# Queries and keys of attention as two fp32r parts in halves of the array, instead of three bf16 parts

## The edit

q and k are split into two parts of type fp32r (one subtraction for each unit instead of three operations), and three pairs of parts make a stack of 48 partitions. Even heads lie in partitions 0 to 63, odd heads in 64 to 127. The maximum goes into two rows instead of three. Cross-attention keys are padded to 78 columns, and a maximum item there holds two heads times two query tiles of one half. The maximum items of self-attention alternate between the halves, one PSUM bank for each, three banks in rotation, as before.

```diff
-STACK = 96
-QPART = (0, 0, 1, 1, 0, 2)
-KPART = (0, 1, 0, 1, 2, 0)
+LP = L + 1
+HALF = 64
+STACK = 48
+QPART = (0, 0, 1)
+KPART = (0, 1, 0)
...
+def chunk(c):
+
+    qt, c = divmod(c, 8)
+    pair, c = divmod(c, 4)
+    kc, par = divmod(c, 2)
+    return qt, 2 * pair + par, kc
...
+        def queries(a, gi, j, rows, first, count):
+
+            p = HALF * (j % 2)
+            return q_ring[gi % a.ring][p:p + rows, j // 2, first:first + count]
...
-                                mm = pe.matmul(ps[:, bank, :], q_ring[slot][0:STACK, j, qt * P:(qt + 1) * P],
-                                               keys(a, gi, j, kc * CH, CH)[0:STACK],
-                                               start=True, stop=True)
+                                for c in range(first, first + count):
+                                    qt, j, kc = chunk(c)
+                                    mm = pe.matmul(ps[:, bank + c - first, :], queries(a, gi, j, STACK, qt * P, P),
+                                                   keys(a, gi, j, STACK, kc * CH, CH), start=True, stop=True)
...
-                            mm = pe.matmul(ps[:, 2 * pr + j % 2, :],
-                                           keys(a, gi, j, kt * P, P)[0:STACK + 3],
-                                           q_ring[slot][0:STACK + 3, j, qc * CH:(qc + 1) * CH],
+                            mm = pe.matmul(ps[0:a.krows, 2 * pr + j % 2, :],
+                                           keys(a, gi, j, STACK + 2, kt * P, a.krows),
+                                           queries(a, gi, j, STACK + 2, qc * CH, CH),
                                            start=True, stop=True)
...
-                    vlink(dve, dve.tensor_tensor(r, full, pt[:, 0, 0:w], ALU.subtract))
-                    vlink(dve, dve.tensor_copy(pt[:, 1, 0:w], r))
-                    dve.tensor_tensor(pt[:, 2, 0:w], r, pt[:, 1, 0:w], ALU.subtract).then_inc(s["split"], 1)
+                    dve.tensor_tensor(pt[:, 1, 0:w].bitcast(F32R), full, pt[:, 0, 0:w], ALU.subtract)\
+                       .then_inc(s["split"], 1)
```

More of the change, by code:

```diff
@@ L17 @@
 BF16 = mybir.dt.bfloat16
+F32R = mybir.dt.float32r
 U32 = mybir.dt.uint32
@@ L48 @@
 PARTS = 4
+CHUNKS = 64
 class Stage:
@@ L65, in __init__, with cross_items, self_items @@
         self.kch = 1 if self.cross else keys // CH
+        self.items = self.cross_items() if self.cross else self.self_items()
+        self.per_group = 8 if self.cross else CHUNKS
+        self.m_end = {}
+        for n, it in enumerate(self.items):
+            if it[0] == "m":
+                self.m_end[it[1]] = n
+        self.weight = [0]
+        for it in self.items:
+            self.weight.append(self.weight[-1] + (it[3] if it[0] == "m" else 1))
+        self.before = []
+        seen = {}
+        for n, it in enumerate(self.items):
+            self.before.append(seen.get(it[-1]))
+            seen[it[-1]] = n
+    def cross_items(self):
         items, late = [], []
         for gi in range(B * G):
[L69 to L77, removed]
+            for c in range(8):
+                items.append(["m", gi, c, 1, 0])
+                if c == 2 and late:
+                    items.append(late.pop())
+            late.append(["t", gi, 0, 0, 0])
         items.append(late.pop())
[L79 to L83, removed]
         for n, it in enumerate(items):
[L85 to L91, removed]
+            it[-1] = 5 + n % 3
+        return [tuple(it) for it in items]
+    def self_items(self):
+        items, late = [], []
+        for gi in range(B * G):
+            for c in range(CHUNKS):
+                items.append(["m", gi, c, 1, 0])
+                if c == 2 and late:
+                    items.append(late.pop())
+            late.append(["t", gi, 0, 0, 0])
+        items.append(late.pop())
+        for n, it in enumerate(items):
+            it[-1] = 5 + n % 3
+        return [tuple(it) for it in items]
     def lead(self, step, quarter=4):
@@ L96, in lead @@
         first = 3 * per - 1 if self.cross else per + 17
-        return min(len(self.items), first + ((4 * step + quarter) * per) // (4 * self.steps))
+        ahead = first + ((4 * step + quarter) * per) // (4 * self.steps)
+        return sum(w <= ahead for w in self.weight[1:])
+def chunk(c):
[3 more added lines that the diff above has]
+    return qt, 2 * pair + par, kc
 SELF0 = Stage("self0", S, ternary=True, quant=True, index=0)
@@ L117, in pool_marks @@
 def pool_marks(a):
[L119 removed]
+    return 7 if a.index < 2 else 14
 def weight_loads(a):
@@ L140, in step_counts @@
         used = len(range(i, groups, a.ring)) if i < a.ring else 0
-        c[f"ldq{i}"], c[f"rl{i}"] = 16 * 6 * used, 16 * 3 * used
-        c[f"ldk{i}"] = 16 * 6 * (i == 0) if a.cross else 16 * 6 * used
+        c[f"ldq{i}"], c[f"rl{i}"] = 16 * 6 * used, 16 * 4 * used
+        c[f"ldk{i}"] = 16 * 12 * (i == 0) if a.cross else 16 * 6 * used
     for n in ("otp", "ocx", "ctp", "cev", "yp", "yev"):
@@ L182, in decoder_kernel, with stack @@
         AW = 36864
+        arena_at = nc.sbuf_base
         arena = sb("arena", [P, AW])
+        def stack(name, n):
+            return nc.alloc_sbuf_tensor_at(name, [P, 2, S], F32R, offset=arena_at + n * 2 * S * 4)
         top = [0]
@@ L211, in decoder_kernel @@
         top[0] = 0
-        q_stack = [cut(4 * S // 2, BF16).rearrange("p (j n) -> p j n", j=4) for _ in range(3)]
-        k_stack = [cut(4 * S // 2, BF16).rearrange("p (j n) -> p j n", j=4) for _ in range(3)]
+        q_stack = [stack(f"q_stack{i}", i) for i in range(3)]
+        k_stack = [stack(f"k_stack{i}", 3 + i) for i in range(3)]
+        cut(6 * 2 * S)
         va = cut(NT * VROW).rearrange("p (t n) -> p t n", t=NT)
@@ L216, in decoder_kernel @@
         proj = [cut(CH) for _ in range(2)]
[L217 to L220, removed]
+        rest = [probs[1][:, i, :] for i in range(2)]
+        roped = [probs[1][:, 2 + i, :] for i in range(2)]
+        parts = [cut(2 * CH).rearrange("p (s n) -> p s n", s=2) for _ in range(PARTS)]
+        mx_raw = cut(CHUNKS)
         mx = cut(2 * 32).rearrange("p (k n) -> p k n", k=2)
-        row_rest = cut(P)
-        row_parts = cut(2 * 3 * P // 2, BF16).rearrange("p (a s n) -> p a s n", a=2, s=3)
+        row_parts = cut(2 * 2 * P).rearrange("p (a s n) -> p a s n", a=2, s=2)
         rec = [cut(H) for _ in range(2)]
@@ L312, in dram @@
             return nc.dram_tensor(name, shape, dt, kind="Internal").ap()
-        q_parts = [dram(f"q_parts{a.index}", [3, D, N], BF16) for a in ATTN]
-        k_parts = [dram(f"k_parts{a.index}", [3, D, B * a.keys], BF16) for a in ATTN]
+        q_parts = [dram(f"q_parts{a.index}", [2, D, N]) for a in ATTN]
+        k_parts = [dram(f"k_parts{a.index}", [2, D, B * a.keys]) for a in ATTN]
         x_d = dram("x_d", [N, D])
@@ L357, in decoder_kernel, with keys @@
             base = {n: v + step_counts(a)[n] for n, v in base.items()}
-        def keys(a, gi, j, first, count):
+        def keys(a, gi, j, rows, first, count):
+            p = HALF * (j % 2)
             if a.cross:
                 b, g = divmod(gi, G)
-                at = (4 * g + j) * B * L + b * L + first
-                return keys_flat[:, at:at + count]
-            return k_stack[gi % a.ring][:, j, first:first + count]
+                at = (2 * g + j // 2) * B * LP + b * LP + first
+                return keys_flat[p:p + rows, at:at + count]
+            return k_stack[gi % a.ring][p:p + rows, j // 2, first:first + count]
+        def queries(a, gi, j, rows, first, count):
+            p = HALF * (j % 2)
+            return q_ring[gi % a.ring][p:p + rows, j // 2, first:first + count]
         def scalar_done(eng, n):
@@ L439, in max_items @@
                         gi = it[1]
-                        if n >= 3:
-                            pe.wait_ge(s["mfree"], o["mfree"] + n - 2)
-                        bank = 5 + n % 3
+                        bank = it[-1]
+                        if a.before[n] is not None:
+                            pe.wait_ge(s["mfree"], o["mfree"] + a.before[n] + 1)
                         if it[0] == "t":
@@ L450, in max_items @@
                         else:
-                            _, _, qt, j, kc = it
+                            _, _, first, count, _ = it
                             slot = gi % a.ring
-                            if a.m_end.get(gi - 1, -1) < n and (qt, j, kc) == (0, 0, 0):
+                            if first == 0:
                                 pe.wait_ge(s[f"ldq{slot}"], o[f"ldq{slot}"] + 16 * 6 * (gi // a.ring + 1))
                                 kslot, kuse = (0, 1) if a.cross else (slot, gi // a.ring + 1)
-                                pe.wait_ge(s[f"ldk{kslot}"], o[f"ldk{kslot}"] + 16 * 6 * kuse)
+                                pe.wait_ge(s[f"ldk{kslot}"], o[f"ldk{kslot}"] + 16 * (12 if a.cross else 6) * kuse)
                             if a.cross:
[L459 to L462, removed]
-                            else:
```

(75 more changed lines are left out.)

33 lines of the change are left out of this document (16 added, 17 removed).

## What the kernel has to compute

```python
q = proj(Wq, bq)                      # (B, 16, 1024, 16)
k = proj(Wk, bk)                      # 1024 keys, or 77 in cross-attention
v = proj(Wv, bv)
att = jnp.einsum('bhtd,bhsd->bhts', q, k) / jnp.sqrt(jnp.asarray(Dh, x.dtype))
att = jax.nn.softmax(att, axis=-1)
y = jnp.einsum('bhts,bhsd->bhtd', att, v)
```

## Baseline

| What | Value |
|---|---|
| median time | 2137.55 us |
| span of the profiled execution | 2135.7 us |
| TensorE busy | 1818.8 us, 85% |
| VectorE busy | 1159.7 us, 54% |
| ScalarE busy | 853.3 us, 40% |
| window 240 to 570 us (steps of the first self-attention) | TensorE 292.87, VectorE 257.08, ScalarE 206.07 us busy, clock 0.95 |
| window 1010 to 1350 us (steps of the second) | TensorE 332.42, VectorE 307.51, ScalarE 206.71 us busy, clock 0.97 |
| window 1350 to 1440 us | TensorE 83.18, VectorE 40.01, ScalarE 59.34 us busy, clock 1.00 |
| cross-attention maxima on TensorE (L460) | 512 matmuls, 40.2 us busy |

### Its profile

How to read it: one execution, slowest core, us unless ns; L and a number is a source line. 1 busy time by engine, 2 the same in 40 slices (tenths; PEclk the granted TensorE clock), 3 DMA queues, 4 the chain that set the end, 5 groups by cost and what they waited for, 6 DMA issues and landing times.

```text
span 2135.7 us, 22338 instructions
## 1 busy us (share of the span) xinstructions
PE 1818.8 (85%) x8516; PEld 868.1 (41%) x8516; DVE 1159.7 (54%) x2389; ACT 853.3 (40%) x1103; POOL 130.7 (6%) x159
## 2 busy tenths in 40 slices
PE   2689999999368569556899999986778999999999
PEld 1232233224134558522322332243264444456666
DVE  6698888854855401178988898545471000000133
ACT  1317776775235112122177767753721211211221
POOL 2000000000011010242000000000100000000000
PEclk7899999999669679878899999997987999999999
DMA  4813222200180335117022222009513010000000
GB/s 139 181 26 70 31 31 31 31 1 1 45 153 18 109 114 193 45 54 168 15 31 31 31 31 31 1 1 223 90 29 118 0 40 0 0 1 0 1 20 20
DMA packets 93130, 115.16 MB, mean 54 GB/s; under 512 B 15863, under 2 KB 69563, under 8 KB 92896
## 3 DMA queue, kind: packets, MB, share of 16 engines
q1 hardware_dynamic: 87888, 107.25, 23.4%
q0 software_dynamic: 5136, 6.49, 1.1%
HBM read 81.58 MB, written 31.93 MB: 53 GB/s over the span
## 4 chain that ended last, share of the span: by engine, by line
PE 69%; DVE 16%; ACT 5%; issue 4%; DMA 4%; POOL 1%; SPq 1%; POOLq 0%; ACTq 0%; DVEq 0%
PE ps L517 12%; PE ps L537 11%; PE ps L464 10%; PE ps L677 8%; PE ps L690 5%; DVE arena L982 4%; ACT arena L837 3%; PE ps L637 3%; PE ps L648 3%; PE ps L701 3%; PE ps L735 3%; PE ps L714 3%; PE ps L387 2%; PE ps L476 2%; PE ps L680 1%
## 5 line engine op out<-in xcount | busy, mean ns | idle before, releaser
L837 ACT ACTIVATE arena<-ps 128x1024 f32<-128x1024 f32 (+1 forms) x576 | 559.5, 1022 | 324.1 <-PE ps L537 322.8
L982 DVE TENSOR_REDUCE arena<-ps 128x1 f32<-128x512 f32 x1024 | 636.6, 681 | 66.6 <-PE ps L464 65.3
L464 PE MATMUL ps<-arena 96*128 96x512 bf16 x1024 | 361.4, 392 | 45.6 <-DVE arena L982 23.4
L537 PE MATMUL ps<-arena 99*128 99x512 bf16 x1152 | 348.0, 387 | 8.6 <-DMA arena<-arena 4.9
L517 PE MATMUL ps<-arena 128*32 128x512 f32 x2304 | 308.3, 607 | 3.8 <-ACT norm L829 2.5
L464 PEld LDWEIGHTS ps<-arena 96*128 96x128 bf16 x1024 | 83.4, 97 | 329.5 <-DVE arena L982 250.7
L877 ACT ACTIVATE arena<-ps,arena 128x512 f32<-128x512 f32 x96 | 66.0, 687 | 306.1 <-PE ps L680 306.1
L677 PE MATMUL ps<-norm,arena 128*128 128x512 f32 x384 | 183.0, 598 | 1.5 <-ACT arena L868 1.5
L537 PEld LDWEIGHTS ps<-arena 99*128 99x128 bf16 x1152 | 104.9, 99 | 172.3 <-ACT arena L837 56.5
L1247 DVE COPY arena<-ps 128x512 f32<-128x512 f32 x16 | 11.1, 691 | 248.5 <-PE ps L692 248.5
L387 PE MATMUL ps<-ident,norm 128*128 128x128 f32 x192 | 44.0, 398 | 109.4 <-DVE norm L924 108.8
(11 more groups left out here) (188 smaller groups left out, 1910.4 us busy)
## 6 DMA issues: line engine op xcount, KB each, us to landing
arena<-q_parts SPq DMA_DIRECT2D x192, 128.0 KB, 6.0
arena<-in_moe_w SPq DMA_DIRECT2D x16, 1024.0 KB, 7.8
q_parts<-arena SPq DMA_DIRECT2D x32, 384.0 KB, 7.3
arena<-k_parts SPq DMA_DIRECT2D x96, 128.0 KB, 7.2
k_parts<-arena SPq DMA_DIRECT2D x16, 384.0 KB, 3.4
arena<-in_fff_w SPq DMA_DIRECT2D x6, 1024.0 KB, 7.6
x<-in_x SPq DMA_DIRECT2D x4, 512.0 KB, 5.6
disp_d<-arena POOLq DMA_DIRECT2D x1, 2048.0 KB, 9.6
```

The costliest lines, as they stand in the source:

```text
L464: mm = pe.matmul(ps[:, bank, :], q_ring[slot][0:STACK, j, qt * P:(qt + 1) * P], keys(a, gi, j, kc * CH, CH)[0:STACK], start=True, stop=True)
L537: mm = pe.matmul(ps[:, 2 * pr + j % 2, :], keys(a, gi, j, kt * P, P)[0:STACK + 3], q_ring[slot][0:STACK + 3, j, qc * CH:(qc + 1) * CH], st ...
L837: act.activation(probs[n % 2][0:a.krows, 2 * pr:2 * pr + 2, :], ps[0:a.krows, 2 * pr:2 * pr + 2, :], ACT.Exp, scale=scale)\
L982: ins = dve.tensor_reduce(mx_raw[:, kc, j * 8 + qt:j * 8 + qt + 1], ps[:, bank, :], AX.X, ALU.max)
```

## Measured

Run time went up by 0.78%.

The changed kernel took 2151.53 us (median of 4, 2143.43 to 2154.61), against 2134.92 us for the kernel before in the same comparison: a ratio of 1.0078, 95% interval 1.0059 to 1.0097. It became 0.8% slower. The profiled executions span 2152.8 and 2135.7 us, 17.1 us apart. The mean clock granted to TensorE over the whole span is 0.876 in the changed kernel and 0.922 in the kernel before.

A forecast was written before the change was run, and what follows sets the result against it. TensorE was taken to bound self-attention steps with maxima, VectorE close behind, and VectorE most projections. 2137 - 38 - 35 + 10 was stated as 2054, with friction 2062 us; range 2015 to 2150 us in 8 of 10 cases.

The forecast's parts named there:

- 2137 - 38 - 35 + 10: Whole kernel: start time less self-attention step and projection gains, plus cross-attention loss; stated as 2054 us.
- 8.1 matmuls of 0.21 us with 1.0 us of value products: Self-attention steps with row maxima: TensorE's work before the change, put at 2.8 us a step.
- a column of fp32r: Scores in self-attention steps: if it costs what a bf16 column does, they save 0.4 us of TensorE.
- The feared two passes: Self-attention steps: fp32r columns take two passes, maxima do not overlap; 0.9 us more per step, near 2290 us; slower 0.18.
- The self-attention steps: Steps with maxima fall to VectorE's 2.6 us; 108 in each of two stages give 43 us, 38 with three banks.
- The projections: The split loses a cast and a subtraction, 1.1 us for each of 52 units; VectorE mostly sets pace: about 35 us.
- a loss of 10 us: Cross stages: 512 products of only 78 columns now load fp32r weights, 10 us lost.

## Looking back

### Why the prediction was wrong

The main cause of the outcome is TensorE's clock. The forecast was 2062 us, 75 us below the kernel before, and the changed kernel took 2151.5 us, 0.8% more than before. The change turned matmuls over 96 rows of the array into matmuls over 48, which lie in one half of the rows (half height), and in four stretches of the kernel the granted clock fell from between 0.85 and 0.96 to between 0.52 and 0.59. The value-projection stretches of the two self-attentions (from the last projection of q and k to the first step, with the maxima that run early) grew by 22.2 us together and the steps of the two cross-attentions by 32.0 us, which is more than all gains. With all 128 rows contracted in these stretches alone (full height; it adds the scores of two heads and so computes another function) the clock was 0.98 and 0.95 in the value-projection stretches and 0.86 and 0.92 in the cross-attention steps, and the kernel took 2127.2 us, against 2172.7 us for the same kernel with the same extra memsets at half height: 45 us. That the type fp32r is not needed for it was shown from the other side: the kernel before, bf16 as it was, with only its maxima cut from 96 to 48 rows, sat at 0.50 of the clock for 300 us from shortly after the first value projection on, and for 147 us in the second self-attention. It took 2366 us, 232 us more than before. By an estimate from one step (3.24 us instead of 2.83 us at full clock, 216 times) 89 us of that are the price of changing between 48 and 99 rows, and not of the clock.

Point by point:

- **The sum itself was added wrongly.** 2137 - 38 - 35 + 10 is 2074 and not 2054, so the stated 2062 us is 12 us below its own terms. And 8.1 matmuls of 0.21 us with 1.0 us of value products make 2.7 us and not 2.8; the measured step of 2.83 us was longer than these terms. Neither slip accounts for a kernel that became slower.
- **A matmul column costs about what it did.** The prediction took a column of fp32r to cost what one of bf16 does. Nearly right: at full height and full clock a matmul of 512 columns took 0.23 us instead of 0.21 us. Two scores in different halves overlapped, 0.40 us for the pair instead of 0.60 us. The Trainium skill, "TensorE: Matmul & The Clock Gate", section "Why this matters for your kernels", says that matmuls of few rows run at the same time when each lies in a row group of its own; the trace agrees. The feared two passes did not come.
- **The self-attention steps were forecast to fall from 2.83 to 2.6 us, 38 us in all.** The mechanism was right: TensorE gave way to VectorE. The size was too large: a step took 2.70 us, as VectorE's four reductions (2.48 us) were followed by 0.21 us of waiting for the first maximum behind the value products, and the measured gain was 25.4 us.
- **The projections were forecast to gain 35 us, since VectorE was said to set their pace.** This step failed. In the first self-attention projections (50.8 to 109 us before, 48.8 to 104 us after) VectorE's work did fall from 38.7 to 23.0 us, but the last projection matmul came only 4.6 us earlier (102.3 instead of 106.9 us), and 2.0 us of that lie before the first one: TensorE was busy for 42.5 of 55.2 us at a clock of 0.83 there, and ScalarE waited 14 us at one place for a store, in both kernels alike. Less work on VectorE did not shorten the stretch by as much, so VectorE did not set the pace of most of it; which of the others did was not taken apart. The projections of self-attention gained 11.7 us, and those of cross-attention lost 4.5 us.
- **Cross-attention was given a loss of 10 us, for fp32r weights.** It lost 33 us (4.5 - 3.7 + 32.0). With all 128 rows contracted its steps still took 57.2 and 53.5 us instead of 47.9 and 46.6 us, 16 us together, so height is worth about 16 us of the 32 in these steps; the other 16 are what stayed of the change there (fp32r with its weight loads, 78 columns, and a clock of 0.86 and 0.92 instead of 0.88 and 0.96), which no run took apart.
- **The clock was not in the sum at all.** This is the step that turned the sign. The prediction counted the time that a matmul takes at full clock and left the clock as it was, so its effect was put at nothing. The runs put 45 us in its place, the worth of the height in the four stretches. By subtraction, an estimate, the changed kernel without it would take about 2106 us, less than the kernel before. The strongest way to a slower kernel that it named, two passes for each column, was the wrong one. The profile before had a hint that was not followed up: its clock was already only 0.85 in the value-projection stretch of the second self-attention and 0.88 in the steps of the first cross-attention, two of the four stretches that fell. The windows that were given as the steps of self-attention (240 to 570 us and 1010 to 1350 us) did not help, as they take in other work: the steps proper, 152.3 to 503.4 us and 1057.1 to 1408.1 us, had TensorE busy for 348.7 and 348.6 of 351 us, at 0.99 of the clock.

The Trainium skill, "TensorE: Matmul & The Clock Gate", section "What's actually happening", describes the lower clock as the default that activity releases. The traces agree that the clock has two levels. But recorded busy time alone did not bring it up: in the run with the maxima of the kernel before cut to 48 rows, the clock stayed at 0.50 through a window of 220 us in which TensorE was recorded busy for 220 us.

What stays open is why the clock falls in some stretches and not in others. All of them mix half-height matmuls with matmuls over 128 rows (value projections, or value products), so that in every run the height and the change between two heights came and went together; no run separates them, and either may be what the clock answers to. Nor is full height enough: with 128 rows contracted in all products of q and k, the steps of the second cross-attention still spent 32 us at 0.50, TensorE busy throughout, and took 63.9 us, where the same matmuls in another run took 53.5 us. In the self-attention steps of the changed kernel the clock was 0.98 to 0.99 on the whole, although they began at the lower level; in the bf16 run with 48-row maxima the same value products did not bring it up for over 200 us. That run's four executions took 2296, 2354, 2378 and 2412 us at mean clocks of 0.887, 0.862, 0.851 and 0.837, so the spread goes with the clock; where the clock rose in the three shorter ones is not shown.

### What to carry to other kernels

Matmuls in one half of the array's rows may be just as fast and still go with a lower clock for everything around them: here the overlap of two halves won 25 us in the steps of self-attention (2.83 to 2.70 us each), while the stretches with a clock near 0.5 grew by 54 us, and the height there was worth 45 us. A term of a sum for TensorE needs its clock beside it, stage by stage, and where a change makes TensorE's work lighter, the clock of that stage is the first thing to ask about. An experiment that fills buffers or adds transfers wants a control with the same additions alone.

### What the runs showed of the hardware that was not expected

- TensorE stayed at the lower clock while it was busy without a gap: 220 of 220 us at 0.50 in the bf16 kernel with its row maxima cut to 48 rows.
- Alternating matmuls of 48 and 99 rows cost time even at full clock: a step of 3.24 us instead of 2.83 us, with a start 0.53 us after a pair of scores instead of 0.43 us.
- VectorE was slower beside GpSimd's memsets: 16 normalising operations took 14.8 us beside them and 5.3 us without. The Trainium skill, "SBUF — State Buffer", section "Summary: rules for kernel authors", names VectorE's two-port modes as a case in which one of the two fully blocks; the trace shows a slowdown of that kind, and does not show the mode.
